# Moving the copy of a row of column scales from VectorE to ScalarE

### What does this kernel compute?

```python
def attn(x):                                   # per core: T = 8192, D = 1024
    lam = sigmoid(log_lambda_raw)
    values = (1 - lam) * (x @ Wb.T + bb)
    h = linear_recurrence(lam, values)         # h[t] = lam * h[t-1] + values[t]
    z = h @ Wc.T + bc + x
    return layernorm(z) * gamma + beta

def ffn(lhs, rhs):                             # both sides rounded to int8
    lhs_scale = absmax(lhs, rows) / 127
    rhs_scale = absmax(rhs, columns) / 127     # the "column scales"
    acc = int8(lhs / lhs_scale) @ int8(rhs / rhs_scale)
    return acc * lhs_scale * rhs_scale

x = layernorm(x + attn(x))
x = layernorm(x + ffn(x))
```

### What does the change do?

The two copies of 512 columns out of `psc` into `csr` are taken from VectorE's program, where they stand after `absmax(1)` and ahead of a scan, and are put into ScalarE's, behind its part of the first norm of tile 1 and ahead of a cast of input (`x_hi(6)`). The waits of the copies are the same; the semaphore that tells of them is now raised by ScalarE.

```diff
@@ TensorE: mm3
                     if i == 0:
-                        e.wait_ge(v_csr, h + 1)
+                        e.wait_ge(a_csr, h + 1)
                         e.wait_ge(ld_rT[0], 64)
                         e.wait_ge(ld_rT[1], 64)
@@ VectorE: mm3_evac
                         if h == 0:
                             e.wait_ge(v_am, 3 * i + 2)
-                            e.wait_ge(v_csr, 2)
+                            e.wait_ge(a_csr, 2)
@@ VectorE: step s
                     norm1_r(i)
                     scan(2 * (s + 2))
                     absmax(i)
-                    if s == 2:
-                        e.wait_ge(p_cs, 1)
-
-                        e.wait_ge(a_rq, 2)
-                        for h in range(2):
-                            e.tensor_copy(csr[:, h * 512:(h + 1) * 512], ps3[h][:]).then_inc(v_csr, 1)
                     scan(2 * (s + 2) + 1)
                     q_round(i)
                     mm3_evac(s - 2)
@@ ScalarE: step s
                     i = s - 1
                     norm1(i)
+                    if s == 2:
+                        e.wait_ge(p_cs, 1)
+
+                        e.wait_ge(a_rq, 2)
+                        for h in range(2):
+                            e.copy(csr[:, h * 512:(h + 1) * 512], ps3[h][:]).then_inc(a_csr, 1)
                     if s + 4 < NH:
                         x_hi(s + 4)
                     norm2(i)
```

More of the change, by code:

```diff
@@ L116, in build_nc @@
         v_bb, p_bc, v_bc = sems("v_bb p_bc v_bc")
-        v_mx, v_cs, a_rA, v_rc, a_rq, p_cs, v_csr = sems("v_mx v_cs a_rA v_rc a_rq p_cs v_csr")
+        v_mx, v_cs, a_rA, v_rc, a_rq, p_cs, a_csr = sems("v_mx v_cs a_rA v_rc a_rq p_cs a_csr")
         ld_rT = sems("ld_rT0 ld_rT1")
```

### Where does the old version spend its time?

One profiled execution on the slowest core, in us unless ns is written; L12 is line 12 of the kernel. 1 busy time (PEld: TensorE's weight loads), 2 busy tenths in 40 slices (PEclk: granted clock), 3 DMA queues, 4 the chain that ended last, 5 costly groups with the idle time before them and its releaser, 6 DMA issues.

```text
span 1613.6 us, 29314 instructions; the slowest of 8 cores (1608.1 to 1613.6 us)
## 1 busy us (share of the span) xinstructions
PE 1574.6 (98%) x10296; PEld 1009.5 (63%) x10296; DVE 1094.1 (68%) x1666; ACT 758.2 (47%) x1248; POOL 655.3 (41%) x264
## 2 busy tenths in 40 slices
PE   6979999999999999999999999999999999999995
PEld 5646566566566566566566566666666666666652
DVE  6976676676676676676676676676676666666666
ACT  5544444444444444444444444444444444444436
POOL 5443443443444434434434434434434434434430
PEclk9989999999999999999999999999999999999998
DMA  9932222222222221221221321322222222222112
GB/s 291 232 78 73 79 79 69 83 79 71 82 79 62 89 79 60 91 80 61 91 79 60 92 79 60 88 80 63 85 82 64 81 83 66 79 85 67 40 46 72
DMA packets 107506, 135.60 MB, mean 84 GB/s; under 512 B 79712, under 2 KB 79712, under 8 KB 106976
## 3 DMA queue, kind: packets, MB, share of 16 engines
q1 hardware_dynamic: 107072, 133.72, 27.9%
q10 hardware_dynamic: 288, 0.01, 0.0%
HBM read 81.27 MB, written 33.55 MB: 71 GB/s over the span
## 4 chain that ended last, share of the span: by engine, by line
PE 91%; DVE 3%; ACT 2%; DMA 2%; issue 1%; POOL 1%; DVEq 0%; ACTq 0%; POOLq 0%; SPq 0%
PE psa L325 39%; PE psb L371 39%; PE psc L391 13%; DMA XT<-xT 1%; PE psc L343 1%; DVE pool L489 1%; PE psa L391 0%; DVE stats L497 0%; POOL xl L255 0%; ACT pool L708 0%; POOL wbl L260 0%; DVE pool L483 0%; DVE stats L471 0%; DMA qrs<-qT 0%; ACT junk L703 0%
## 5 line engine op out<-in xcount | busy, mean ns | idle before, releaser
L284 POOL TENSOR_TENSOR hl<-gS,hh 128x1024 bf16<-128x1024 f32 x64 | 138.2, 2160 | 465.5 <-ACT hh L685 465.5
L255 POOL TENSOR_TENSOR xl<-XT,xh 128x1024 bf16<-128x1024 f32 x64 | 147.9, 2311 | 410.3 <-ACT xh L649 410.3
L465 DVE SCALAR_TENSOR_TENSOR pool<-psb,pool 128x512 f32<-128x512 f32 x128 | 88.3, 691 | 282.9 <-PE psb L371 282.4
L325 PE MATMUL psa<-xh,wbh 128*128 128x256 bf16 x2048 | 246.3, 274 | 11.7 <-ACT wbh L655 9.7
L325 PE MATMUL psa<-xl,wbh 128*128 128x256 bf16 x2048 | 244.5, 273 | 2.0 <-POOL xl L255 2.0
L325 PE MATMUL psa<-xh,wbl 128*128 128x256 bf16 x2048 | 245.1, 273 | 0.0
L371 PE MATMUL psb<-wch,hl 128*128 128x512 bf16 x1024 | 241.9, 379 | 0.0
L371 PE MATMUL psb<-wch,hh 128*128 128x512 bf16 x1024 | 241.9, 379 | 0.0
L371 PE MATMUL psb<-wcl,hh 128*128 128x512 bf16 x1024 | 241.9, 379 | 0.0
L391 PE MATMUL psc<-qrs,qT 128*128 128x512 bf16 x992 | 227.0, 382 | 10.5 <-DVE csr L614 9.0
L471 DVE SCALAR_TENSOR_TENSOR stats<-stats,small 128x1 f32<-128x1 f32 x192 | 222.2, 1157 | 22.1 <-DVE stats L522 0.8
(11 more groups left out here) (85 smaller groups left out, 1490.8 us busy)
## 6 DMA issues: line engine op xcount, KB each, us to landing
XT<-xT SPq DMA_DIRECT2D x64, 512.0 KB, 4.7
pool<-x SPq DMA_DIRECT2D x64, 512.0 KB, 5.5
y<-pool SPq DMA_DIRECT2D x64, 512.0 KB, 2.6
pool<-wcT SPq DMA_DIRECT2D x4, 1024.0 KB, 11.2
pool<-rhsT SPq DMA_DIRECT2D x7, 512.0 KB, 10.9
pool<-wbT SPq DMA_DIRECT2D x3, 1024.0 KB, 15.0
pool<-wbT SPq DMA_DIRECT2D x2, 512.0 KB, 8.0
qT<-qb SPq DMA_TRANSPOSE x64, 3.0
```

The source lines that it names most:

```text
L255: e.tensor_tensor(xl[c & 1][:, h * 1024:(h + 1) * 1024], XT[m % 2][:], xh[c & 1][:, h * 1024:(h + 1) * 1024], OP.subtract).then_inc(g_xl, 1)
L284: e.tensor_tensor(hl[c & 1][:, h * 1024:(h + 1) * 1024], gS[:, h * 1024:(h + 1) * 1024], hh[c & 1][:, h * 1024:(h + 1) * 1024], OP.subtrac ...
L325: ins = e.matmul(ps1[b][:, jo * CT:(jo + 1) * CT], wt[:, kk * D + j * 128: kk * D + (j + 1) * 128], xt[p][:, kk * CT:(kk + 1) * CT], start ...
L465: e.scalar_tensor_tensor(zh, ps2[h][:], 1.0, zh, OP.mult, OP.add, accum_out=sc(i, f"szn{h}")).then_inc(v_z, 1)
```

### How long did it take before?

| | us |
|---|---|
| time, median of 3 runs (1615.18 to 1615.55) | 1615.41 |
| the profiled execution: its time | 1615.2 |
| its span, core 2, the slowest (cores 1608.1 to 1613.6) | 1613.6 |
| TensorE busy | 1574.6 (98%) |
| VectorE busy | 1094.1 (68%) |
| ScalarE busy | 758.2 (47%) |
| TensorE waits for the copies to `csr`, core 2, once | 9.0 |
| the same on core 3 and on core 5 | 10.5 and 7.9 |
| VectorE's two copies to `csr`, from 108.59 on | 1.29 |
| granted TensorE clock, 100 to 110 us, 110 to 117 us, 117 to 140 us | 0.76, 0.61, 1.00 |

### Did it help?

Run time went down by 0.71%.

| | before | after |
|---|---|---|
| time, median of 4 executions (range), us | 1615.48 (1615.18 to 1616.18) | 1604.25 (1603.97 to 1604.32) |
| ratio, 95% interval | | 0.9929 [0.9916, 0.9941] |
| span of the profiled core, us | 1613.6 (core 2) | 1602.4 (core 1) |
| mean span of the eight cores, us | 1610.7 | 1600.7 |
| mean granted TensorE clock, by core | 0.993 to 0.995 | 0.996 to 0.997 |

The kernel is 11.2 us faster (1615.48 - 1604.25). All times and ratios here leave out the executions in which four of the cores showed a lower granted clock than the other four and took longer. The slowest core is another one than before, so starts that differ by a microsecond between the two traces are differences of the cores and of their prologues.

What follows compares the result with a forecast made beforehand. The prediction took TensorE to bound the kernel where the change acts. Wait 8.98 us plus lower-clock loss 2.80 us gave 11.8 us; 1615.4 - 11.8 = 1603.6 us, range 1601.8 to 1607.0.

Steps and rivals of the forecast that it cites:

- The wait vanishes whole: TensorE's 8.98 us standstill before the first quantized product, until VectorE's copy of the scales frees the PSUM banks, disappears entirely.
- The clock does not fall: First quantized product after the pause takes 3.62 us instead of 6.42 us at a lower clock, saving 2.80 us.
- ScalarE has the room: On ScalarE both copies, at most 1.05 us each, and the delayed cast fit in 5.10 us idle; nothing behind moves.
- The transposed transfers are there in time: Transposed weights and activations, next to end TensorE's wait, land by 95.8 and 99.4 us at the longest landing, 6.0 us.
- My strongest way to the other side: Rival: transposes land only near 109 us, the same wait gets another name, time stays 1615 us; chance of same 0.04.
- no other wait that the pause had covered: Caveat: the next waits of that tile, covered by the pause before, might keep a few us of it.
- The gain reaches the end: After the first quantized product TensorE runs without a pause up to the last tiles, whose tail moves along.
- Both terms: At TensorE's first quantized product: the wait, 8.98 us, plus the loss at a lower clock, 2.80 us; sum 11.8 us.

### Why was the prediction right?

The main cause of the outcome: the first quantized product writes the two PSUM banks in which the row of scales lies, and before the change VectorE copied that row out only behind the whole norm of tile 1, 13 us after it was there (11.7 to 14.5 us over the cores). TensorE, which is busy 98% of the time and has no other wait between the prologue and the tail, stood still for 7.7 to 10.6 us (8.3 us in the mean of the cores) and then ran its first 16 matmuls at a lower clock, for another 1.7 to 2.8 us. With the copies done at 97.6 us on the core profiled, 3.85 us before TensorE wants the banks, both are gone: 1615.48 to 1604.25 us. Over the stretch from the turning of the scales to the second quantized product this is 40.9 us before and 30.5 us after, in the mean of the cores, so the gain lies in this one place.

- **The wait vanishes whole.** Predicted 8.98 us, read from the slowest core. After the change the product starts without a wait on all eight cores. That it is the place and not the engine is shown from both sides: with the copies as early but still on VectorE the ratio was 0.9928 [0.991, 0.9946], the same as the 0.9929 of the change; with the copies on ScalarE but late it was 0.999 [0.9979, 1.0], with waits of 5.5 to 7.9 us.
- **The clock does not fall.** Predicted 2.80 us, the difference between the slow product of 6.42 us and a normal one of 3.62 us. After the change the granted clock is 1.00 from 100 to 117 us, against 0.76 (100 to 110 us) and 0.61 (110 to 117 us) before, and the product takes 3.62 us. That the pause is its cause is shown by the kernel before with 40 matmuls in the pause: the scales came no earlier, and the product took 3.61 or 3.62 us on seven of eight cores; on the eighth, where 2.88 us of waiting was left behind the 40 matmuls, it took 4.94 us. The Trainium skill, in "TensorE: Matmul & The Clock Gate", Part 1, says that the array's clock is halved after idleness and comes back after sustained work; the trace agrees: the granted clock was 0.55 over the product behind the pause, and 1.00 again from 117 to 140 us.
- **ScalarE has the room.** Predicted: two copies of at most 1.05 us each inside an idle stretch of 5.10 us. Measured: 0.59 us each. On core 2, the core that I had read, they began at 96.25 us, as read, with 4.14 us of the stretch left; on the core profiled after the change ScalarE first waited 0.86 us for TensorE to turn the scales, and 3.19 us were left. The delayed cast cost nothing.
- **The transposed transfers are there in time.** I bounded their landing at 99.4 us from the longest landing of the tile; the product that needs them had no wait for them on any core. My strongest way to the other side, that these transfers end the same wait near 109 us, did not occur, and no other wait that the pause had covered came to light.
- **The gain reaches the end.** TensorE's waits after the change are those of the prologue and of the tail (5.8 and 1.6 us for the transposes of the last tiles, as before). VectorE runs behind TensorE for a tile: it empties the next output of the second product at 116.27 us, though that was ready at about 110 us. But TensorE writes those banks again only from 129.22 us on, and without a wait.
- **The size.** 11.8 us predicted, 11.2 us measured. Both terms were those of one core: core 2 had 8.98 + 2.80 us, while the mean over the cores was 8.3 + 2.0 = 10.3 us (the second figure from the six cores whose 16 matmuls are all in the trace), and the mean span of the cores fell by 10.0 us (1610.7 to 1600.7). The same sum would have been 9.4 us for core 1 and 12.3 us for core 3, so that 11.8 us came within 0.6 us is in part luck. The time is that of the slowest core, and which one that is changed: the cores come to the turning of the scales at different times, and without the pause these decide. After the change core 1, the slowest, turns them last (95.36 us), and core 5, the fastest, first (92.74 us).

### What carries over to other kernels?

When the bounding engine has one long wait, look at when the awaited data was ready and not only at who delivered it: here the row was ready 13 us before it was copied, because the copy stood late in an engine's program order. Moving it ahead of the long chain was worth the whole wait here on either of two engines, and the engine that was idle at that moment gave more margin (3.85 us on the slowest core with ScalarE, against a wait of 0.97 us with VectorE). Add to the wait what the matmuls behind it lose at the lower clock, which here was a fifth of the gain in the mean (2.0 of 10.3 us).

### What did the runs show of the hardware?

- The loss at the lower clock is not the same for each pause. Waits of 7.7 to 10.6 us cost 1.7 to 2.8 us afterwards, and not in the order of their lengths: the core with the longest, 10.55 us, lost 1.8 us (5.41 us for the product), the one with 8.98 us lost 2.8 us. With most of the pause filled, a rest of 2.50 us left the product at 3.61 us on one core, and a rest of 2.88 us made it 4.94 us on another.
- VectorE's norm operation on two SBUF tensors took 3.45 us while GpSimd was at work beside it (from 95.54 us on in the kernel before; GpSimd from 95.55 us on), and 1.28 us in the next tile (128.03 us), when GpSimd was idle. The norm's second operation took 3.05 us (from 99.23 us on), against 1.28 us. These two stand ahead of the copies, so this is part of why they came so late; no run without GpSimd's work was made. The Trainium skill, in "GPSIMD Engine Reference", section 1, Specifications, says that GpSimd shares its SBUF interfaces with VectorE and that VectorE instructions with two SBUF inputs contend with it. The trace agrees: the operation that slowed down has two inputs in SBUF, and the same engine's copies out of PSUM, which have none, took 1.27 us for the two while GpSimd was busy (98.91 us on core 2 of the kernel with early copies on VectorE) and 1.29 us while it was idle (108.59 us in the kernel before).
